# The values' product ahead of PV in the even steps of a decoder layer

**Profiler page.** One profiled execution on the slowest core, in us unless ns is written; L12 is line 12 of the kernel. 1 busy time (PEld: TensorE's weight loads), 2 busy tenths in 40 slices (PEclk: granted clock), 3 DMA queues, 4 the chain that ended last, 5 costly groups with the idle time before them and its releaser, 6 DMA issues.

```text
span 249.2 us, 6463 instructions
## 1 busy us (share of the span) xinstructions
PE 226.4 (91%) x2360; PEld 203.7 (82%) x2360; DVE 180.4 (72%) x471; ACT 135.6 (54%) x467; POOL 109.8 (44%) x159
## 2 busy tenths in 40 slices
PE   7789999999699889999878998999999899999991
PEld 7678888989589679888557887999798888999981
DVE  2498777798656974596984799855999468868863
ACT  3479467678535486773655433565453565444550
POOL 2386598547823756162453012541224322432432
PEclk9999999999999999999999999999999999999999
DMA  4995021367610015012034030330000000000000
GB/s 136 333 414 216 26 72 30 89 153 248 155 39 3 0 38 159 4 18 83 1 85 109 3 102 0 102 97 0 3 3 22 7 0 3 1 24 0 3 22 22
DMA packets 17704, 17.61 MB, mean 71 GB/s; under 512 B 3262, under 2 KB 16072, under 8 KB 16712
## 3 DMA queue, kind: packets, MB, share of 16 engines
q1 hardware_dynamic: 16808, 16.66, 22.5%
q10 hardware_dynamic: 864, 0.53, 0.7%
HBM read 11.69 MB, written 5.25 MB: 68 GB/s over the span
## 4 chain that ended last, share of the span: by engine, by line
PE 63%; DVE 14%; DMA 7%; issue 5%; ACT 5%; POOL 3%; SPq 1%; POOLq 0%; DVEq 0%; ACTq 0%
PE bank L1240 11%; PE bank L1005 10%; PE bank L1006 8%; PE bank L1007 8%; PE bank L1011 6%; PE bank L1049 5%; PE bank L1088 4%; PE bank L1075 3%; PE bank L1221 3%; ACT EX L641 3%; PE bank L1204 3%; DMA q_rows<-QT 2%; DMA QP<-q_rows 2%; DVE NMX L825 2%; PE bank L1130 2%
## 5 line engine op out<-in xcount | busy, mean ns | idle before, releaser
L641 ACT ACTIVATE EX<-bank,NMX 128x128 f32<-128x128 f32 x128 | 45.7, 368 | 39.0 <-DVE NMX L825 38.9
L512 POOL TENSOR_TENSOR EX<-EX,RCP 128x512 f32<-128x512 f32 x32 | 33.5, 1048 | 41.1 <-DVE RCP L927 40.8
L621 ACT ACTIVATE SG<-bank 128x512 f32<-128x512 f32 x32 | 19.1, 598 | 39.0 <-PE bank L1007 39.0
L1240 PE MATMUL bank<-WD,HT 128*128 128x128 f32 x256 | 35.1, 280 | 2.0 <-DVE MR L890 1.0
L1240 PEld LDWEIGHTS bank<-WD,HT 128*128 128x128 f32 x256 | 31.2, 191 | 3.6 <-DVE HT L871 2.5
L523 POOL TENSOR_TENSOR Z<-WY,Z 128x256 f32<-128x256 f32 x27 | 19.7, 729 | 32.6 <-ACT WY L634 32.6
L851 DVE SCALAR_TENSOR_TENSOR SG<-SG,bank 128x512 f32<-128x512 f32 x32 | 21.9, 684 | 16.5 <-ACT SG L621 16.4
L878 DVE COPY PTs<-bank 128x512 f32<-128x512 f32 x32 | 22.0, 689 | 13.0 <-PE bank L1011 12.9
L818 DVE TENSOR_REDUCE NMX<-bank 128x4 f32<-128x512 f32 x32 | 21.8, 682 | 9.8 <-PE bank L1130 9.8
L641 ACT ACTIVATION_READ_ACCUMULATOR EX<-bank,NMX 128x1 f32 x128 | 26.2, 205 | 0.0
L678 ACT ACTIVATE E<-bank 128x512 f32<-128x512 f32 x32 | 17.6, 594 | 12.9 <-PE bank L1204 12.9
(11 more groups left out here) (157 smaller groups left out, 594.7 us busy)
## 6 DMA issues: line engine op xcount, KB each, us to landing
k_rows<-KT SPq DMA_DIRECT2D x12, 192.0 KB, 4.0
KP<-k_rows SPq DMA_DIRECT2D x4, 576.0 KB
q_rows<-QT SPq DMA_DIRECT2D x12, 192.0 KB, 2.4
QP<-q_rows SPq DMA_DIRECT2D x4, 576.0 KB
RAWG<-in_L_ffn_gate_w SPq DMA_DIRECT2D x1, 1024.0 KB, 9.9
RAWU<-in_L_ffn_up_w SPq DMA_DIRECT2D x1, 1024.0 KB, 11.8
WD<-in_L_ffn_down_w SPq DMA_DIRECT2D x1, 1024.0 KB, 10.8
WV<-in_L_attn_Wv SPq DMA_DIRECT2D x1, 512.0 KB, 8.0
```

What stands on the lines that cost most here:

```text
L512: g.tensor_tensor(e, e, RCP[:, n % 4, :, None].broadcast_to([P, HU, P]), ALU.mult).then_inc(s["p_norm"], 1)
L641: ins = a.activation(EX[:, n % 3, j * P:(j + 1) * P], bank[S_BANK[n % 3]][:, j * P:(j + 1) * P], ACT.Exp, bias=NMX[:, n % 4, j:j + 1], acc ...
L1240: ins = mm(to[:, h2 * D:(h2 + 1) * D], HT[:, f % 2, i, h2 * P:(h2 + 1) * P], WD[:, e, i, :], start=i == 0, stop=i == 1)
```

**Starting point.**

| what | before |
|---|---|
| time, median of 3 runs | 253.86 us (253.16 to 254.65) |
| profiled execution | 250.98 us, its span 249.2 us |
| TensorE matmuls busy | 226.4 us (91%) |
| VectorE busy | 180.4 us (72%) |
| ScalarE busy | 135.6 us (54%) |
| GpSimd busy | 109.8 us (44%) |
| TensorE busy, 95 to 120 us | 24.66 of 25.00 us |
| share of TensorE in the chain that ended last | 63% |

**Reference program.**

```python
x = _layernorm(x + _L0_attn_ref(x, ...))        # 8 sequences x 128 tokens x 128 features; 16 heads of 64
x = _layernorm(x + _L0_xattn_ref(ctx, x, ...))  # 16 heads of 8 over 128 context rows, masked
x = _layernorm(x + _L0_ffn_ref(x, ...))         # top 2 of 8 experts, inner width 256
# _L0_attn_ref:
x = (latents - mu) * rsqrt(var + 1e-05) * ln_gamma + ln_beta
q, k, v = x @ Wq, x @ Wk, x @ Wv                # per head
scores = einsum('bhqd,bhkd->bhqk', q * scale, k * scale)
out = einsum('bhqk,bhkd->bhqd', softmax(scores), v) @ Wo
```

**Modification.** In the even steps the values' product is issued ahead of PV; the order in which the shared banks are handed out follows. VectorE, ScalarE and GpSimd keep their programs but for the banks they read.

```diff
@@ bank_order
         out += [("t", t) for t in t_products(n)]
+        out += [("v", k) for k in value_stage(n)]
         out += [("o", k) for k in output_stage(n)]
-        out += [("v", k) for k in value_stage(n)]
         out += [("pt", n - PT_LAG)] if 0 <= n - PT_LAG < NU else []
@@ TensorE's loop
                 for k in scores_stage(n):
                     stage_scores(k)
+                for k in value_stage(n):
+                    stage_values(k)
                 for k in output_stage(n):
                     stage_outputs(k)
-                for k in value_stage(n):
-                    stage_values(k)
```

**Forecast.** The prediction took TensorE as nearly always busy where the change acts (24.66 of 25 us). Its terms, -1.1 - 0.3 + 0.5 = -0.9 us, led to 253.0 us, between 250.8 and 255.4.

**Effect.** Slower: a run takes 0.78% more time than it did.

The changed kernel takes 255.5 us (median of 13 runs, 254.12 to 257.25) against 253.49 us before (13 runs, 252.52 to 254.91). The ratio is 1.0078, with an interval of 1.0045 to 1.0111. The forecast was 253.0 us, at most 255.4. Some executions of a kernel run in a slower state, and the ratios here leave those out, so that a ratio need not be the quotient of the two medians beside it.

A forecast was written before the change was run, and what follows sets the result against it.

The forecast's parts named there:

- gain of 1.1 us: Even steps of the first attention: 0.11 us pause before the values' product goes in 15 steps, 1.7 us, two thirds on the path.
- 0.3 us from PV's waits for the copied probabilities: First attention's even steps: PV's waits for copied PTs, 0.6 us in 2, can be filled with the values: -0.3 us.
- price of the rotation, 0.5 us: Shared banks: value bank asked for one item earlier, four more matmuls (0.60 us) can wait for ScalarE's copy: about +0.5 us.
- VectorE's idle time takes it: PV's copy on VectorE comes about 0.3 us later where it was last; VectorE's idle time takes that, so no cost counted.

**Why the forecast was wrong.**

**Main cause.** The change is slower because it moves two hand-overs, and both then end later by more than TensorE saves. The larger is the rotation of the four shared banks: a product waits for the item four places before it to be copied out, and with the values one place earlier, the item that used to wait for VectorE's copy of PV waits for ScalarE's copy of the values. The smaller is PV's own lateness where the first norm hangs on it. With the granted clock held by small matmuls in TensorE's longest wait, the new order in all even steps but the three ahead of a first norm cost 1.48 us (253.02 against 251.54 us), and in those three steps alone 0.83 us (252.37 us).

**The gain of 1.1 us was oversized.** The forecast took 0.11 us from each step, for the pause between PV and the values, and let two thirds of it reach the end. The pause did go: the weight loads of the values had sat idle 2.6 us on issue and now show none. But the even step read from the traces shortens by only 0.08 us up to the transposes (2.63 against 2.71 us), and the transposes behind PV give 0.06 us of it back.

**The 0.3 us from PV's waits for the copied probabilities went into the next waits.** The figure behind it, 0.6 us in 2, was the idle time of PV's weight loads; PV itself started 0.19 us late in each of those two steps and no longer does. But the queries' products near 26 and 32 us then waited 0.63 and 0.40 us instead of 0.21 and 0.25 us. At the scores ahead of the first norm, near 53 us, TensorE was 0.25 us ahead of the trace before, 0.06 us of it from before the first changed step. So five of the fifteen steps had brought hardly 0.2 us from both gains together, where the forecast took 1.4 us for all.

**The price of the rotation, 0.5 us, was too small.** The mechanism was named: an item more falls behind the wait for the values' copy, VT. Its size came from adding one item of four matmuls, beside waits of 4.2 us in 4 that hold weight loads and matmuls together (1.9 us in 2 for the matmuls). In the trace of the changed kernel it is a whole new wait at 78 us (0.55 us; 0.82 us in the two traces with this order there and the small matmuls), 1.16 us instead of 0.91 us near 95 us, where eight matmuls instead of four stand behind VT, and a wait of 2.21 us near 132 us in place of 0.56 and 1.03 us: some 1.4 us in all. The reason is ScalarE's order: VT comes behind four exponentials and a weight cast, so making the values 1.1 us earlier did not bring VT earlier; it starts 3.30 us behind the keys' product in the traced step of either kernel. In the step near 78 us, VT at 77.69 us follows the cast of 77.17 us, although the values' last matmul began at 75.68 us. The Trainium skill, in "TensorE: Matmul & The Clock Gate", section "Architectural detail: the array is 16× 32×32, not 1× 128×128", calls ScalarE's queue strictly first in, first out; the trace agrees, with VT at 77.69 us right behind the cast that is issued before it. With the banks of the change and the old order of TensorE, the stretch from 72 to 122 us still grew from 49.80 to 50.77 us; with the new order and the old banks it grew to 50.14 us; with both, 50.86 us.

**"VectorE's idle time takes it" was the step that failed for the late PV.** The forecast set the delay of PV's copy at 0.3 us, where the turned probabilities are copied next, and let idle time take it. In step 12 what comes next is the norm: statistics, queries, their trip through memory. There VectorE waits 0.84 us for PV, the copy starts at 51.75 us instead of 51.25 us, and the queries' transposes at 55.66 us instead of 55.16 us, although TensorE was ready 0.25 us sooner. From the scores of that step to these transposes it took 2.72 us instead of 1.97 us; with only the three norm steps changed 2.73 us, with those three put back 1.99 us. In the second of the three steps, near 85 us, TensorE lost 0.40 us more, in waits for VT and for the turned probabilities and not for the norm; in the third it lost nothing of this kind.

**The fall of the clock in the changed trace is not the difference.** It cost that execution 1.6 us between 70 and 74 us, where the profiled execution before had the full clock. But forty small matmuls in the wait ahead of it took 1.3 us off the changed kernel (254.19 us) and 2.1 us off the kernel before (251.37 us), so both lose it in most runs. Among executions with these matmuls whose mean granted clock was 0.995 or more, the eight of the kernel before took 250.75 to 252.57 us and the two of the changed kernel 252.90 and 253.94 us: at an equal clock the change still costs. From 72.6 to 74.1 us the granted clock was 0.50, and sixteen score matmuls took 2.03 us in that fall and 1.16 us at 1.00. The two levels are the 2.4 and 1.2 GHz of the Trainium skill's "TensorE: Matmul & The Clock Gate", section "What's actually happening"; the trace agrees in kind, with matmuls 1.75 times as long.

**What stays open.** With the small matmuls the kernels are 2.65 to 2.8 us apart, the parts add up to 2.3 us, and without them the difference is 2.0 us. How much a later fall of the clock near 132 us adds, which the traces of both kernels show in some executions, was not separated. That the 1.48 us are the rotation's is read from traces, one execution each: the kernel with the new banks alone took 252.07 us, only 0.5 to 0.7 us over the kernel before with the same matmuls on other chips, which is not clear of the noise.

**What to carry to other kernels.**

Swapping two products that share rotating buffers swaps more than their order: list, for each item that follows, whose copy it will now wait for, and look up when that copy really ends, which is set by the copying engine's own queue. Moving a product ahead of another delays the second by the whole of the first (PV by 0.7 us here); ask at each step what hangs on it, as one step in eight may stand on the way to a long transfer. And compare profiled executions only after looking whether each is typical of its timed runs.

**What the runs showed of the hardware.**

- A product of the split kind (three matmuls of high and low parts) pays for what it follows: from its first matmul to its second it took 0.22 to 0.23 us behind PV, 0.20 us behind the projection, and 0.11 to 0.13 us right behind another split product. The projection works in whole tiles of 128*128 as the split products do, and PV in tiles of 128*64, so that the tile is not the main reason. Following its own kind was worth 0.08 us in a step, and not for free: transposes behind PV took 0.50 us instead of 0.44 us to the next product.
- Forty small matmuls in a wait of about 2.9 us for a transfer, doing no useful work, made the kernel before 0.9% faster (251.37 us, ratio 0.9914). The granted clock behind the wait was 1.00 in every trace with them, and the median of the mean clocks of the timed executions rose from 0.980 to 0.992. That is about as much as the change studied cost.
